# Local attention by token tiles: projections with tokens in the partitions, 64-by-128 blocks, one softmax over all heads

### What is the reference?

```python
# h: (batch, n = 1024, 128); 8 heads of 64; windows of 64; two layers
def layer(x, wqkv, qs, ksc, wo, ...):
    h = shift_token(x)
    q, k, v = split_into_heads(h @ wqkv)
    q, k = rotary_xpos(l2norm(q) * qs, l2norm(k) * ksc)   # t*cos*s + rotate_half(t)*sin*s
    # a query i sees the keys i-64 .. i:  mask = (i < j) | (i > j + WINDOW) | (j == -1)
    o = softmax(where(mask, -max, q * 8 @ k.T)) @ v
    x = x + o @ wo
    h = layernorm(shift_token(x)) @ w1 + b1
    a, g = split(h, 2)
    return x + (a * gelu(g)) @ w2 + b2
```

### What was edited?

- A local layer now goes through 8 tiles of 128 tokens in one pipeline of 10 slots, without a border between projections and attention. The places for the next sequence's work are four in every slot.
- q, k and v of a tile are projected with the tokens in the partitions (three 512-column products). The swapped q and k are read from the same PSUM banks with the halves of each head exchanged. The rotary tables, scaled per layer, are turned into this layout once, during the first block of the first sequence. Norms are row sums on VectorE.
- GpSimd adds the two rotated parts and multiplies by the inverse norms; eight transposes bring q and k back to features in the partitions.
- Scores are products of 64 queries by 128 keys (16 in a tile), each in a quarter of the array. Maxima, subtraction, exponentials, sums and division each are one operation over all eight heads (1024 columns). Eight transposes of the weights and 16 value products follow.
- v is also kept shifted by 64 tokens, by DMAs inside SBUF (15 in a layer). ScalarE takes all copies out of PSUM in this part.

The core of the diff (SyncE, TensorE, ScalarE, VectorE, GpSimd; most removed lines are cut, they stand in the listing above):

```diff
                     sp.dma_start(mlp_w[:, :], mlp_d[l]).then_inc(mlp_loaded.sem, 16)
-                    sp.dma_start(lvec[:, :], lvec_d[l]).then_inc(mlp_loaded.sem, 16)
+                    for i in range(NT):
+                        sp.wait_ge(v_sb2.sem, v_sb2.at(li, i + 1))
+                        sp.dma_start(v_shift[DH:P, shift_slot(i), :, :], v_win[0:DH, i, :, :]).then_inc(v_moved[i % 3].sem, 16)
+                        if i + 1 < NT:
+                            sp.dma_start(v_shift[0:DH, shift_slot(i + 1), :, :], v_win[DH:P, i, :, :]).then_inc(v_moved[i % 3].sem, 16)
...
+                def project(i):
+
+                    cols = h_s[:, i * P:(i + 1) * P]
                     if i:
...
+                        pe.wait_ge(rotated.sem, rotated.at(li, i))
+                    mm(ps[:, 0, :], cols, wq, start=True, stop=True).then_inc(qk_tile.sem, 1)
+                    mm(ps[:, 1, :], cols, wk, start=True, stop=True).then_inc(qk_tile.sem, 1)
+
+                def turn_qk(i):
+
+                    pe.wait_ge(v_sb2.sem, v_sb2.at(li, i + 1))
+                    if i >= 2:
+                        pe.wait_ge(o_sb.sem, o_sb.at(li, i - 1))
+                    pe.wait_ge(rot_done.sem, rot_done.at(li, i + 1))
+                    for kind, bank in enumerate((5, 2)):
+                        for hp in range(PAIRS):
+                            last = nc.tensor.transpose(ps[:, bank, hp * P:(hp + 1) * P],
+                                                       rot[:, i % 2, (kind * PAIRS + hp) * P:(kind * PAIRS + hp + 1) * P], ident)
+                        last.then_inc(qk_turned.sem, 1)
+
+                def mask_bank(i, bank):
+                    mm(ps[:, bank, :], ident16, band_mask if i else first_mask, start=True, stop=False)
+
+                def scores(i):
+
+                    for hp in range(PAIRS):
+                        for bank, e, u in ((3, 0, 0), (3, 1, 1), (4, 1, 0), (4, 0, 1)):
+                            rows = slice(e * DH, (e + 1) * DH)
+                            last = mm(ps[u * DH:(u + 1) * DH, bank, hp * P:(hp + 1) * P],
+                                      q_rot[rows, hp, u * DH:(u + 1) * DH],
+                                      k_rot[rows, hp, i * P + u * DH:i * P + u * DH + P], start=False, stop=(hp == PAIRS - 1))
+                    last.then_inc(s_ps.sem, 1)
+
+                def turn_p(i):
+
+                    pe.wait_ge(p_norm.sem, p_norm.at(li, i + 1))
+                    for a, bank in enumerate((2, 5)):
+                        if a:
+                            pe.wait_ge(v_sb2.sem, v_sb2.at(li, min(i + 3, NT)))
+                        for hp in range(PAIRS):
+                            last = nc.tensor.transpose(ps[:, bank, hp * P:(hp + 1) * P],
+                                                       p_win[:, i % 2, (a * PAIRS + hp) * P:(a * PAIRS + hp + 1) * P], ident)
+                        last.then_inc(pt_ps.sem, 1)
+
+                def values(i):
+
+                    pe.wait_ge(v_moved[i % 3].sem, v_moved[i % 3].at(li, 32 * (i // 3) + (32 if i + 1 < NT else 16)))
+                    pe.wait_ge(pt_sb.sem, pt_sb.at(li, 2 * i + 2))
+                    for hp in range(PAIRS):
+                        for a, e, u in ((0, 0, 0), (0, 1, 1), (1, 1, 0), (1, 0, 1)):
+                            last = mm(ps[e * DH:(e + 1) * DH, 2, hp * P + u * DH:hp * P + (u + 1) * DH],
+                                      v_win[:, i, 2 * hp + e, :] if u else v_shift[:, shift_slot(i), 2 * hp + e, :],
+                                      p_turned[:, a, hp * P + u * DH:hp * P + (u + 1) * DH], start=True, stop=True)
+                    last.then_inc(o_ps.sem, 1)
+
+                for n in range(SLOTS):
+                    if n < NT:
+                        project(n)
+                    next(aside, None)
+                    if 1 <= n <= NT:
+                        turn_qk(n - 1)
+                        if n >= 2:
+                            pe.wait_ge(s_sub.sem, s_sub.at(li, n - 1))
+                        mask_bank(n - 1, 3)
+                    if n < NT:
+                        if n:
+                            pe.wait_ge(qk_sb.sem, qk_sb.at(li, 2 * n - 1))
+                        mm(ps[:, 5, :], h_s[:, n * P:(n + 1) * P], wv, start=True, stop=True).then_inc(v_ps2.sem, 1)
+                    if 1 <= n <= NT:
+                        pe.wait_ge(qk_sb.sem, qk_sb.at(li, 2 * n))
+                        mask_bank(n - 1, 4)
+                        scores(n - 1)
+                    next(aside, None)
                     if n >= 2:
...
+                        turn_p(n - 2)
+                    next(aside, None)
+                    if n >= 2:
+                        values(n - 2)
+                    next(aside, None)
+                pe.wait_ge(o_sb.sem, o_sb.at(li, NT))
...
+            def layer_part(li, l, aside):
+                def square(i):
+                    for kind in range(2):
+                        act.wait_ge(qk_tile.sem, qk_tile.at(li, 2 * i + kind + 1))
+                        if i and kind == 0:
+                            act.wait_ge(sq_sum.sem, sq_sum.at(li, i))
+                        fn(squares[:, kind * HALF:(kind + 1) * HALF], ps[:, kind, :], ACT.Square).then_inc(sq_sb.sem, 1)
+
+                def take_qk(i):
+                    act.wait_ge(qk_turned.sem, qk_turned.at(li, 2 * i + 1))
+                    fn(q_rot[:, :, :], ps[:, 5, :].rearrange("p (h n) -> p h n", h=PAIRS), ACT.Copy).then_inc(qk_sb.sem, 1)
+                    act.wait_ge(qk_turned.sem, qk_turned.at(li, 2 * i + 2))
+                    fn(k_rot[:, :, WIN + i * P:WIN + (i + 1) * P], ps[:, 2, :].rearrange("p (h n) -> p h n", h=PAIRS), ACT.Copy).then_inc(qk_sb.sem, 1)
+
+                def take_v(i):
+                    act.wait_ge(v_ps2.sem, v_ps2.at(li, i + 1))
+                    fn(v_win[:, i, :, :], ps[:, 5, :].rearrange("p (h d) -> p h d", h=HEADS), ACT.Copy).then_inc(v_sb2.sem, 1)
+
+                def norms(i):
+                    tables(ACT.Ln)
+                    act.wait_ge(sq_cl.sem, sq_cl.at(li, i + 1))
+                    fn(ssq[:, i % 2, :], ssq[:, i % 2, :], ACT.Ln, scale=2.0 ** 20).then_inc(rn_ln.sem, 1)
+                    act.wait_ge(rn_ln.sem, rn_ln.at(li, i + 1))
+                    fn(rn[:, i % 2, :], ssq[:, i % 2, :], ACT.Exp, bias=cst("ln_1024"), scale=-0.5).then_inc(rn_ex.sem, 1)
+
+                def take_p(i):
+                    for a, bank in enumerate((2, 5)):
+                        act.wait_ge(pt_ps.sem, pt_ps.at(li, 2 * i + a + 1))
+                        fn(p_turned[:, a, :], ps[:, bank, :], ACT.Copy).then_inc(pt_sb.sem, 1)
+
+                def take_o(i):
+                    act.wait_ge(o_ps.sem, o_ps.at(li, i + 1))
+                    fn(ff[:, :, i * P:(i + 1) * P], ps[:, 2, :].rearrange("p (h n) -> p h n", h=PAIRS), ACT.Copy).then_inc(o_sb.sem, 1)
+
+                def exps(i):
+                    act.wait_ge(s_sub.sem, s_sub.at(li, i + 1))
+                    fn(p_win[:, i % 2, :], p_win[:, i % 2, :], ACT.Exp).then_inc(p_sb.sem, 1)
+
+                for n in range(SLOTS):
+                    if n < NT:
+                        square(n)
+                    next(aside, None)
+                    if 1 <= n <= NT:
+                        take_qk(n - 1)
+                    if n < NT:
+                        take_v(n)
+                    next(aside, None)
+                    if n < NT:
+                        norms(n)
+                    if n >= 2:
+                        take_p(n - 2)
+                    next(aside, None)
+                    if n >= 2:
+                        take_o(n - 2)
+                    if 1 <= n <= NT:
+                        exps(n - 1)
+                    next(aside, None)
                 next(aside, None)
 
...
+                def by_head(a):
+                    return a.rearrange("p k (h d) -> p k h d", h=HEADS)
+
+                def by_kind(kind, i, lo, hi):
+                    return tab[:, l, i, kind:kind + 2, lo:hi].rearrange("p k (u d) -> p k u d", u=1).broadcast_to((P, 2, HEADS, hi - lo))
+
+                def rotate(i):
+                    half = DH // 2
+                    cos_part, sin_part = by_head(halves(rot[:, i % 2, :])), by_head(halves(rot_sin))
+                    dve.wait_ge(sq_sb.sem, sq_sb.at(li, 2 * i + 2))
+                    tt(cos_part, by_head(both(0)), by_kind(0, i, 0, DH), ALU.mult)
+                    if i:
+                        dve.wait_ge(rot_sum.sem, rot_sum.at(li, i))
+                    for lo, hi in ((0, half), (half, DH)):
+                        last = tt(sin_part[:, :, :, lo:hi], by_head(both(0))[:, :, :, half - lo:DH - lo], by_kind(2, i, lo, hi), ALU.mult)
+                    last.then_inc(rotated.sem, 1)
+
+                def sums_of_squares(i):
+                    nc.vector.tensor_reduce(ssq[:, i % 2, :], squares.rearrange("p (h d) -> p h d", d=DH), axis=AX, op=ALU.add).then_inc(sq_sum.sem, 1)
```

(153 more changed lines are left out.)

220 lines of the change are left out of this document (44 added, 176 removed).

### What does the profiler show before the change?

One profiled execution on the slowest core, in us unless ns is written; L12 is line 12 of the kernel. 1 busy time (PEld: TensorE's weight loads), 2 busy tenths in 40 slices (PEclk: granted clock), 3 DMA queues, 4 the chain that ended last, 5 costly groups with the idle time before them and its releaser, 6 DMA issues.

```text
span 3752.7 us, 48261 instructions
## 1 busy us (share of the span) xinstructions
PE 3152.2 (84%) x15856; PEld 1704.8 (45%) x15856; DVE 2072.1 (55%) x4981; ACT 1854.4 (49%) x3937; POOL 854.7 (23%) x804
## 2 busy tenths in 40 slices
PE   3588897988878899788988889888897988979897
PEld 1254453544535445444444444444454544535444
DVE  3346465565546565475654746546465565554554
ACT  2237454464535555355543655437454374543443
POOL 0013130231302223032230313213131131302231
PEclk7798998989989999889999899998998989989999
DMA  1000000100000000100001000010000100000000
GB/s 50 0 29 1 23 1 1 35 1 23 1 32 4 3 21 1 35 1 18 7 1 35 1 20 4 1 35 1 23 1 1 35 1 23 1 1 29 18 7 6
DMA packets 25402, 49.95 MB, mean 13 GB/s; under 512 B 3888, under 2 KB 20656, under 8 KB 22832
## 3 DMA queue, kind: packets, MB, share of 16 engines
q1 hardware_dynamic: 25136, 46.58, 3.7%
HBM read 42.38 MB, written 4.19 MB: 12 GB/s over the span
## 4 chain that ended last, share of the span: by engine, by line
PE 63%; DVE 15%; ACT 14%; issue 5%; POOL 2%; SPq 0%; ACTq 0%; DVEq 0%; DMA 0%; POOLq 0%
PE ps L552 10%; PE ps L342 7%; PE ps L502 6%; PE ps L598 5%; PE ps L611 5%; PE ps L654 4%; PE ps L583 4%; ACT p_win L698 3%; PE ps L627 3%; DVE top_s L1255 3%; PE ps L558 3%; PE ps L547 2%; PE ps L514 2%; PE ps L348 2%; PE ps L660 2%
## 5 line engine op out<-in xcount | busy, mean ns | idle before, releaser
L698 ACT ACTIVATE p_win<-ps,neg_top,rn_q 128x192 f32<-128x192 f32 x1024 | 514.1, 508 | 530.3 <-DVE neg_top L1259 530.0
L1365 POOL TENSOR_TENSOR p_win<-p_win,rden 128x384 f32<-128x384 f32 x512 | 437.1, 854 | 936.6 <-DVE rden L1272 936.6
L1355 POOL TENSOR_TENSOR big<-work 128x512 f32<-128x512 f32 x128 | 163.0, 1274 | 1676.2 <-DVE work L1243 1675.9
L552 PE MATMUL ps<-h_s,layer_w 128*128 128x512 f32 x1024 | 488.4, 601 | 4.0 <-ACT h_s L698 4.0
L1255 DVE TENSOR_REDUCE top_s<-ps 128x2 f32<-128x384 f32 x512 | 284.3, 555 | 320.9 <-PE ps L583 316.7
L598 PE MATMUL ps<-const,p_win 128*128 128x128 f32 x1920 | 329.8, 293 | 137.2 <-ACT work L698 95.9
L1243 DVE SCALAR_TENSOR_TENSOR work<-ps,lvec,rotary_table 128x512 f32<-128x512 f32 x512 | 359.7, 741 | 19.7 <-PE ps L552 5.9
L611 PE MATMUL ps<-work,v_win 128*64 128x128 f32 x3840 | 332.8, 290 | 20.4 <-DVE ff L1277 20.4
L598 PEld LDWEIGHTS ps<-const,p_win 128*128 128x128 f32 x1920 | 208.4, 145 | 270.5 <-POOL p_win L1365 196.7
L583 PE MATMUL ps<-big 64*128 64x192 f32 x2048 | 329.2, 401 | 0.0
L552 PEld LDWEIGHTS ps<-h_s,layer_w 128*128 128x128 f32 x1024 | 185.7, 190 | 202.6 <-issue 195.9
(11 more groups left out here) (210 smaller groups left out, 4750.9 us busy)
## 6 DMA issues: line engine op xcount, KB each, us to landing
layer_w<-in_layers SPq DMA_DIRECT2D x16, 1536.0 KB, 7.1
mlp_w<-in_mlps SPq DMA_DIRECT2D x16, 533.0 KB, 5.6
x_in<-in_x SPq DMA_DIRECT2D x8, 512.0 KB, 4.6
out<-work SPq DMA_DIRECT2D x8, 512.0 KB, 3.8
rotary_table<-in_table SPq DMA_DIRECT2D x1, 2048.0 KB, 10.0
front_w<-in_front SPq DMA_DIRECT2D x1, 1408.0 KB, 5.7
work<-in_mask SPq DMA_DIRECT2D x1, 256.0 KB, 4.6
lvec<-in_lvecs SPq DMA_DIRECT2D x16, 6.5 KB, 6.0
```

The costliest lines, as they stand in the source:

```text
L552: mm(ps[:, kind, :], wqk[:, kind, hp, :], cols, start=True, stop=True).then_inc(qk4_ps.sem, 1)
L698: return nc.scalar.activation(out, in_, func, **more)
L1365: add(p, p, rden[:, (n - 1) % 4, :].rearrange("p (e u) -> p e u", u=1).broadcast_to((P, 2, KEYS)), ALU.mult).then_inc(p_norm.sem, 1)
```

### What were the times without the change?

| what | value |
|---|---|
| time, median of 3 runs | 3751.25 us (3749.68 to 3751.38) |
| profiled execution: its own time, span in the trace | 3754.52 us, 3752.7 us |
| TensorE matmul busy | 3152.2 us (84%) |
| TensorE weight load busy (overlaps matmul) | 1704.8 us (45%) |
| VectorE busy | 2072.1 us (55%) |
| ScalarE busy | 1854.4 us (49%) |
| GpSimd busy | 854.7 us (23%) |
| TensorE busy in the stretch from 696.62 to 851.96 us | 134.42 us |
| table loads of ScalarE | 150 and 83, 1283 ns each |
| granted clock of TensorE over the execution | 0.926 of full speed |

### Faster or slower?

Change in run time: -5.3%.

The changed kernel took 3555.1 us (median of 4 runs, 3545.25 to 3561.71) against 3751.3 us of the kernel before: a ratio of 0.9474, 95% interval 0.9449 to 0.9499, 196 us less. The forecast was 411 us less.

What follows compares the result with a forecast made beforehand. TensorE was taken as the bound; eight 13.5 us slots (108 us), about 10 filling and 12 draining made 130 us a layer, 25 less, 16 times: 400 us less. Forecast 3340 us, range 3130 to 3570.

Steps and rivals of the forecast that it cites:

- the term for inserted work: In each slot of a local layer, the next batch's inserted work adds about 2.3 us, within a 13.5 us slot.
- full-width passes and inserted work line up in one chain: Local layers, slower case: a slot takes 17 us, a layer 160 us, 3830 us in all; chance of slower 0.09.
- the base: Local attention before the change: 155.3 us from first local projection to output projection, sixteen times, 2485 us in all.
- The work of TensorE in a tile: Projections, transposes, masks, scores and value products of one new tile: 10 us on TensorE, 80 us a layer.
- the filling and draining of a layer: Ends of each local layer: about 10 us to the first turned tile, 12 to drain the last, clock low afterwards.
- VectorE's round: VectorE's work per tile: six 1024-column passes and a few small ones, about 8 us, fitting under TensorE's slot.

Runs made afterwards that it cites:

- both links of the loop shortened: Changed kernel with ScalarE's norms moved behind its copies of the turned weights and VectorE's lower bound on the row sums removed: 3578.9 us, ratio 0.9532.

### Why was the forecast wrong?

The forecast was 3340 us, 411 us less; measured were 3555.1, 196 us less. The direction was right, the size twice too large.

**Main cause: the first block of the next sequence, which is put piece by piece between the layers' own work, costs the new layers more than it cost the old ones.** Without inserted work the new layer takes 103.6 us against 129.3, 25.7 us less. With it, the means are 147.9 against 152.1. So it adds 44.3 us to a layer where it added 22.8, and 21.5 us in each of 14 layers are 301 us. Part of that is work that only moved. The new layers have more places: the two layers of a sequence hold 99 of its VectorE operations, where they held 62. The stretches between the sequences, which hold the rest, are 13.2 us shorter each, 93 us in all, so that 208 us are left of the 301. Runs without the mixing give a smaller figure. With the first block behind the layers in both kernels, the layers alone differed by 24.6 us each, 393 us in all, and the whole kernels by 327 us (4521.9 against 4195.2). That is 131 us more than the 196 of the change. The other 66 us of the 393 were lost outside the layers, and why stays open.

**Why it costs more.** In the kernel before TensorE was busy 115 of the 129 us of a bare layer, and most of VectorE's share of the inserted work hid behind it. In the new one TensorE is busy 71 of 104 us, VectorE 69, and work passes between them and ScalarE in every slot. On the chain of waits inserted VectorE work made up 6.2 and 5.3 us of a first and a second layer before, and 18.0 and 21.7 after (the chain's pieces added up by line); that is 28 us a sequence. VectorE was busy for 41 us more in the two layers than in two bare ones before, and for 68 us more after. The direct test agrees: 128 row sums of 1.21 us, one in each tile, 155 us in all, added 32 us to the kernel before and 119 us to the changed one. A new layer with inserted work grew by 9 to 10 us of the 9.7 added to it, a bare one by 1.3 to 1.9. So the bare pipeline still has room on VectorE, and a layer that holds inserted work has none left for more of it, although VectorE is busy only 100 of its 144 us.

**The step that failed was the term for inserted work.** The forecast was 130 us a layer, 18 of them for inserted work at 2.3 us a slot, and so about 112 for the layer without it. Measured were 103.6 without it, 8 us less than forecast, and 44.3 for the inserted work. The 2.3 us came from no row; they are about TensorE's own share (134.4 busy us against 115.2 in a bare layer of the kernel before, 19 us). The forecast had named the danger that full-width passes and inserted work line up in one chain, but gave it little weight. That the gain of a bare layer, 25.7 us, is nearly the forecast one of 25 is luck: the 25 were for a layer with the work in it, from too long a base and too small a term.

**A second step: the base.** 155.3 us were taken for all sixteen layers from one of them. Second layers take 149.0 and the last sequence's 129.3, so that the base was 2388 us and not 2485. The layers were forecast to fall from 2485 to 2080 us, by 405, and fell from 2388 to 2278, by 110: 97 us of the difference are the base, and 198 the new layers. The 93 us won between the sequences had no term.

**The work of TensorE in a tile was put too high, not too low.** The 16 score products of a tile took 1.04 us at full clock (next start less start) where 2.4 were forecast. A bare layer has 71 us of TensorE work, part of it at half clock, where 80 at full clock were forecast.

**The lower clock was named only for the filling and draining of a layer; it came up in its middle too** (0.89 over 3425 to 3482 us, inside a bare layer). Time at the lower level rose from about 555 to 1025 us of the execution. TensorE's pieces on the chain lay 249 us at that level before and about 505 after. At full clock they would have taken half, so that by the chain the lower clock cost at most half the difference, about 128 us (an estimate). It hardly bears on the dearer inserted work: a first and a second layer had 23.0 and 16.9 us of such pieces, a bare one 18.3. Two more products a tile in TensorE's waits, whose result nobody reads, raised the clock of a bare layer from 0.84 to 0.93 and shortened it from 103.6 to 100.7 us, with TensorE busy for 6.8 us more; over the whole kernel they cost 104 us. So the clock is a real term, of about 3 us a bare layer at least, and not the main one.

**GpSimd's hold on VectorE was not foreseen.** VectorE's round was put at 8 us a tile; the groups add up to 9.0 (1.22 + 2 x 0.68 + 1.21 + 1.34 + 1.21 + 1.22 + 1.22 + 0.20), and the 1.34 are VectorE's lower bound on the row sums of squares, over 16 columns only, which lasts until GpSimd's add beside it ends. With GpSimd's rotation cut to 16 columns the bound took 175 ns and the kernel 3418.5 us, 140 us less; the price of the inserted work stayed at 47.7 us a layer, so that the hold is not what made it dear. Taken out alone, the bound gave only 19 us: a bare layer fell to 95.2 and 93.2 us, and those with inserted work grew by 1 and 2 us. VectorE's unchanged operations ran into the hold instead, which gave back 76 of the bound's 171 us; why the rest brought so little is open. Page SBUF — State Buffer of the Trainium skill, section Who interferes with whom, says that VectorE in a two-port mode and GpSimd block each other for a whole instruction, and that a VectorE operation with two SBUF inputs contends with a GpSimd one that reads SBUF. The trace agrees: the row sums over 1024 columns, with one input, took 1208 ns beside the same add, and a product of two SBUF operands went from 1.28 us in the kernel before to 2.61.

**What stays open.** Taking out the bound, moving ScalarE's norms behind its copies of the turned weights, and both, shortened a bare layer to 94, 94 and 87 us, and left the layers with inserted work at 150, 154 and 153. What paces these was not found: added VectorE work lengthens them in full, but taking VectorE's bound away doesn't shorten them. That the first block's own chain, passed from engine to engine at fixed places, sets their pace would fit, and was only argued. How the 140 us of GpSimd's rotation split into its hold and its own work is open too.

### What carries over to other kernels?

Work put between the pieces of another pipeline was cheap here while TensorE bound and the others had room; the change that levelled the engines took that room away. So price the inserted work anew, engine by engine, and look at a stretch of the trace without it and one with it, and at how much of the work each holds. Take the base of a forecast from all repetitions of a stretch and not from one. Before a short VectorE operation is removed for its long duration, look at what GpSimd does beside it: here part of the wait moved to other operations.

### What did the runs show of the hardware?

- GpSimd's 1024-column add (2.35 us) held up some VectorE operations that read SBUF: the 16-column bound took 1335 ns beside it and 175 ns with the add cut to 16 columns, and a scan with two inputs went from 2.29 us in the kernel before to 3.63. Single-input row sums were not held (1208 ns).
- Small products in different quarters of the array were cheap: 16 products of 64 x 64 weights by 128 columns of fp32 took 1.04 us at full clock, 65 ns each, where four on column halves took 0.59 us, 148 ns each. Page TensorEngine Tiling (Array Packing) of the Trainium skill, section Key Properties, says that different tiles can load and multiply in parallel; the trace fits that.
- In a bare layer of the changed kernel TensorE was busy 71 of 103.6 us and was granted 0.84 of full speed. With two more products a tile it was busy 78 of 100.7 us and was granted 0.93; with no added product but both links of the loop shortened, 64 of 85.0 us, also 0.93.
